# Adaptive-layernorm block on 8 cores: the second 512-column piece of w1 multiplied in three passes in all four blocks, in another order

**Profiler page.** The page is one execution under the profiler, slowest core; times in us unless marked ns, Lnnn a source line. Parts: engine busy times, 40 slices in busy tenths (PEclk is TensorE's granted clock), DMA queues, the critical chain, the costliest instruction groups (busy, mean ns, idle before and its releaser), DMA issues.

```text
span 110.5 us, 2352 instructions; the slowest of 8 cores (109.1 to 110.5 us)
## 1 busy us (share of the span) xinstructions
PE 104.4 (94%) x867; PEld 75.5 (68%) x867; DVE 75.6 (68%) x196; ACT 73.4 (66%) x126; POOL 66.2 (60%) x64
## 2 busy tenths in 40 slices
PE   6998899999999999999999999999999999999980
PEld 3433575868898887566567677886557667988980
DVE  2818727999979664599979973364573999973042
ACT  4934877594378799998799978998756952503000
POOL 7940078598499989744799999298309369000000
PEclk9999999999999999999999999999999999999999
DMA  1989999999999999999868574699800039990011
GB/s 58 190 278 327 328 318 308 292 268 288 251 240 341 168 203 387 381 277 320 284 177 228 139 266 129 255 242 304 258 9 0 0 34 160 207 168 0 6 47 47
DMA packets 14615, 22.61 MB, mean 205 GB/s; under 512 B 2118, under 2 KB 5446, under 8 KB 14604
## 3 DMA queue, kind: packets, MB, share of 16 engines
q1 hardware_dynamic: 13616, 20.63, 64.0%
q0 software_dynamic: 832, 1.69, 9.2%
q10 hardware_dynamic: 156, 0.14, 0.5%
HBM read 22.19 MB, written 0.26 MB: 203 GB/s over the span
## 4 chain that ended last, share of the span: by engine, by line
PE 54%; DVE 15%; POOL 10%; ACT 9%; DMA 6%; issue 3%; SPq 1%; DVEq 0%; ACTq 0%
PE ps L1640 6%; POOL rot L543 6%; DMA xk<-in_x_keys 6%; PE ps L1591 5%; PE ps L1450 5%; PE ps L1416 5%; PE ps L1382 5%; POOL wq_lo L537 4%; ACT kt L729 3%; PE ps L1484 3%; DVE h_lo L945 3%; DVE wq_lo L962 3%; PE ps L1219 2%; PE ps L1196 2%; PE ps L393 2%
## 5 line engine op out<-in xcount | busy, mean ns | idle before, releaser
L537 POOL TENSOR_TENSOR wq_lo<-wq_raw,wq_hi 128x512 fp32r<-128x512 f32 x9 | 13.3, 1491 | 8.6 <-ACT wq_hi L677 8.5
L393 PE MATMUL ps<-wq_hi,h_lo 128*128 128x512 f32 x36 | 15.6, 432 | 0.1
L395 PE MATMUL ps<-wq_hi,h_hi 128*128 128x512 f32 x36 | 14.2, 394 | 0.0
L394 PE MATMUL ps<-wq_lo,h_hi 128*128 128x512 f32 x36 | 14.1, 391 | 0.0
L1298 PE MATMUL ps<-twos 128*128 128x512 f32 (+2 forms) x22 | 10.5, 627 | 1.6 <-DVE twos L869 1.1
L772 ACT ACTIVATE probs<-ps 128x512 f32<-128x512 f32 (+1 forms) x16 | 10.9, 703 | 1.2 <-PE ps L1428 0.8
L624 POOL TENSOR_TENSOR w_lo<-w,w_hi_later 128x512 fp32r<-128x512 f32 (+1 forms) x8 | 7.8, 998 | 5.6 <-DVE h_lo L1104 4.6
L1022 DVE CUSTOM_DVE_ANT_0 masked<-ps,mask_late 128x512 bf16<-128x512 f32 x16 | 10.5, 688 | 0.8 <-PE ps L1382 0.7
L1298 PEld LDWEIGHTS ps<-twos 128*128 128x128 f32 x22 | 4.6, 228 | 7.3 <-issue 4.9
L1382 PE MATMUL ps<-kt,qt 128*128 128x512 f16 (+1 forms) x32 | 9.1, 328 | 0.4 <-ACT v_sb L746 0.2
L552 POOL TENSOR_TENSOR wm<-wm 128x512 f32<-128x512 f32 x5 | 7.1, 1430 | 3.8 <-ACT wm L672 3.5
(11 more groups left out here) (171 smaller groups left out, 268.2 us busy)
## 6 DMA issues: line engine op xcount, KB each, us to landing
wm<-in_wmod SPq DMA_DIRECT2D x4, 1024.0 KB, 9.8
w<-in_w1t SPq DMA_DIRECT2D x3, 1024.0 KB, 10.0
w<-in_w2t SPq DMA_DIRECT2D x3, 1024.0 KB, 8.9
wm<-in_wmod SPq DMA_DIRECT2D x4, 512.0 KB, 9.2
wq_raw<-in_qkv_w SPq DMA_DIRECT2D x2, 1024.0 KB, 12.0
xk<-in_x_keys SPq DMA_DIRECT2D x4, 256.0 KB, 6.4
wq_raw<-in_qkv_w SPq DMA_DIRECT2D x4, 256.0 KB, 9.0
ow<-in_out_w SPq DMA_DIRECT2D x1, 1024.0 KB, 12.2
```

What stands on the lines that cost most here:

```text
L393: eng.matmul(out_ap, l_lo, r_hi, start=k == 0, stop=False, skip_group_check=True)
L394: eng.matmul(out_ap, l_hi, r_lo, start=False, stop=False, skip_group_check=True)
L395: mm = eng.matmul(out_ap, l_hi, r_hi, start=False, stop=k == len(lhs) - 1, skip_group_check=True)
L537: pool.tensor_tensor(wq_lo[:, n, k, :], wq_raw[:, n, k, :], wq_hi[:, n, k, :].bitcast(F32), ALU.subtract).then_inc(s_wql_pool, 1)
```

**Old kernel.**

| what | value |
|---|---|
| time, median of 3 runs | 112.61 us (112.55 to 113.03) |
| the profiled execution | 112.29 us, its span on the slowest core 110.5 us |
| spans of the 8 cores | 109.1 to 110.5 us, granted TensorE clock 0.996 to 1.0 |
| TensorE matmul busy | 104.4 us (94%) |
| VectorE, ScalarE, GpSimd busy | 75.6, 73.4, 66.2 us |
| chain that ended last, by engine | PE 54%, DVE 15%, POOL 10%, ACT 9%, DMA 6% |

**Reference program.**

```python
def _L0_ffn_ref(x, c1_w, c2_w, w1, w2t):        # x: (2, 512, 512), w1: (1792, 512), w2t: (1792, 512)
    inter = xf @ c1_w.T @ c2_w.T
    blk = inter.reshape(B * T, n_blocks, SPARSITY)
    idx = jnp.argmax(blk, axis=-1) + jnp.arange(0, INTER, SPARSITY)
    w1_g = w1[idx]
    w2_g = w2t[idx]
    h = jax.nn.relu(jnp.einsum('bkm,bm->bk', w1_g, xf))
    out = jnp.einsum('bk,bkm->bm', h, w2_g)
...
h = _layernorm(x, axis=-1) * (1 + ca) + sa
x = x + ga * _L0_attn_ref(h, ...)
h = _layernorm(x, axis=-1) * (1 + cb) + sb
x = x + gb * _L0_ffn_ref(h, ...)
```

**Change tried.** The second piece (n = 1) is split in all its blocks and runs in the order k = 2, 3, 1, 0. `SPLIT_W1` has twelve entries instead of ten: (0,2), (0,3), (1,2), (1,3), (2,2), (2,3), (1,1), (1,0), (3,0) to (3,3). ScalarE's first batch of eight highs so ends with (1,1) and (1,0) where it ended with (3,0) and (3,1), which join (3,2) and (3,3) in its second batch; GpSimd makes the lows (1,1) and (1,0) behind (2,3), ahead of the DMAs for `w2_lo`.

```diff
-        WHOLE_W1 = [(n, k) for n in range(NP - 1) for k in range(KB // 2)]
-        SPLIT_W1 = [(n, k) for n in range(NP) for k in range(KB) if (n, k) not in WHOLE_W1]
+        WHOLE_W1 = [(n, k) for n in (0, 2) for k in range(KB // 2)]
+        SPLIT_W1 = [(n, k) for n in range(3) for k in range(KB // 2, KB)] + [(1, 1), (1, 0)] + [(3, k) for k in range(KB)]
+        W1_ORDER = [range(KB), (2, 3, 1, 0), range(KB), range(KB)]
...
-        def three_passes(eng, out_ap, lhs, rhs, ks):
+        def three_passes(eng, out_ap, lhs, rhs, ks, first=0, last=KB - 1):
...
-                eng.matmul(out_ap, l_lo, r_hi, start=k == 0, stop=False, skip_group_check=True)
+                eng.matmul(out_ap, l_lo, r_hi, start=k == first, stop=False, skip_group_check=True)
                 eng.matmul(out_ap, l_hi, r_lo, start=False, stop=False, skip_group_check=True)
-                mm = eng.matmul(out_ap, l_hi, r_hi, start=False, stop=k == len(lhs) - 1, skip_group_check=True)
+                mm = eng.matmul(out_ap, l_hi, r_hi, start=False, stop=k == last, skip_group_check=True)
...
-            def units(n, ks=range(KB)):
+            def units(n, ks=None):
                 at, cols = PIECES[n]
+                ks = ks or W1_ORDER[n]
...
-                                      [(w1_hi(n, i), w1_lo[n][:, i, :]) for i in range(KB)], [k])
-                if ks[-1] == KB - 1:
+                                      [(w1_hi(n, i), w1_lo[n][:, i, :]) for i in range(KB)], [k], W1_ORDER[n][0], W1_ORDER[n][-1])
+                if ks[-1] == W1_ORDER[n][-1]:
                     mm.then_inc(s_hp, 1)
```

**Estimate beforehand.** The prediction took TensorE's nearly gapless matmuls from 85.7 us on to set the end. It summed 112.61 us less 0.33 us saved on two blocks to 112.28 us, and predicted 112.3 us, range 111.9 to 112.75 us.

**Effect.** About level: a run takes 0.36% less time than it did.

The changed kernel takes 112.33 us (median of 21 runs, 111.71 to 112.77) against 112.68 us for the kernel before, run beside it (21 runs, 112.14 to 113.09). The medians are 0.35 us apart; the ratio is 0.9964 with a 95% interval of 0.9948 to 0.9979.

What follows compares the result with a forecast made beforehand.

Steps and rivals of the forecast that it cites:

- That TensorE sets the end without a gap: From 85.7 us on the chain of waits is almost only back-to-back matmuls, so what TensorE is spared shortens the kernel.
- The price of the passes: Piece 1 on TensorE: two whole blocks take 1.72 us, two split ones 1.39 us, so three passes save 0.33 us.
- That the lows arrive in time: GpSimd's lows (1,1) and (1,0) ready at 86.9 and 88.1 us; TensorE asks at 88.4 and 89.1 us.
- That the DMAs for w2_lo and the lows of piece 3 hardly move: DMAs move from 87.35 to 88.1 us, ending at 90.7; piece 3's lows waited for marks until 90.86 us anyway.
- That ScalarE's larger second batch just fits: Before the second modulation: batch grows by 0.71 us against 0.82 us idle, leaving 0.1; a miss costs a tenth or two.
- The named way to a slower kernel: GpSimd and VectorE hinder each other, 85.6 to 88.1 us; lows taking twice 1.25 us give 113.8 us; slower by over 0.5%: 0.09.

**Why the prediction held, and where its rival was half right.**

The prediction gave 112.3 us, in a range of 111.9 to 112.75 us, and no difference by half a per cent as the likeliest; measured were 112.33 us against 112.68 us, ratio 0.9964 (0.9948 to 0.9979). The saving was put at 0.33 us; the medians differ by 0.35 us and the changed stretch of the trace by 0.36 us. The main cause of the gain is what it named: TensorE alone sets the end of this stage, and a block in three passes holds it for 0.69 us where a whole f32 product holds it for 0.86 us. Two blocks save 0.35 us: TensorE's stretch from the first split pass of piece 0 to the first sum with w2 took 9.54, 9.88 and 10.24 us with none, two and four blocks of piece 1 whole and everything else as in the change.

- **That TensorE sets the end without a gap** held. This stretch went from 9.90 to 9.54 us, and what follows stayed at 12.37 us on every core: nothing was given back. With the added work of ScalarE and GpSimd kept but two blocks multiplied whole, the stretch was 9.88 us and the time ratio, in the longer of two comparisons, 1.0005 (0.9988 to 1.0023), in the shorter 0.9981 (0.9963 to 0.9998). The mean span of the eight cores, which scatters less than the slowest one's, was 0.05 and 0.08 us below that of the kernel before in the two, against 0.42 us with the change. With four blocks whole the ratio was 1.0045 (1.0016 to 1.0073) and the stretch 10.24 us, the same step of 0.35 us once more.
- **The price of the passes**, 1.72 us for two whole blocks against 1.39 us for two split ones, was read from the chain of waits, where each matmul counts by how much it moves the end. The mean duration of a record would have misled: a pass of 512 columns lasts 0.39 us in the timeline, because records overlap, but moves the end by 0.23 us. A whole block is two records of 0.59 us, and so by durations 1.18 us would have stood against three times 0.39, or 1.17 us: no gain at all.
- **That the lows arrive in time** held: the last low was forecast for 88.1 us and ended at 87.94 us, in an execution that was 0.16 us ahead at this stage, and 1.0 us before TensorE multiplied that block. It rests on the order of the blocks. With the order 0, 1, 2, 3 and all else as in the change, TensorE waited 1.1 us for the same low and the kernel took 112.9 us against 112.13 us before on that chip, ratio 1.0077 (1.0048 to 1.0106): the three passes without the new order would have made the kernel slower.
- **That the DMAs for w2_lo and the lows of piece 3 hardly move** held: the lows of piece 3 started at 91.03 us instead of 90.86 us, still behind VectorE's marks. In an execution 0.16 us ahead that is 0.33 us later, which is what VectorE's slowed multiply lost, and not the DMAs.
- **That ScalarE's larger second batch just fits** held: 0.20 us of idle time was left where 0.1 us was forecast. The prediction left out that the first batch grows as well, by 0.43 us, for two highs of 512 columns in place of two of 256. That this cost nothing was luck as far as the prediction goes: ScalarE stood idle for 1.14 us behind that batch before and for 0.71 us after.
- **The named way to a slower kernel, GpSimd and VectorE hindering each other, was half there.** VectorE was hindered and GpSimd was not. The pair of f16 multiplies that runs beside a new low took 1.09 us instead of 0.75 us, and went back to 0.75 us when the two lows were held until the multiplies were done. The prediction had put the cost on GpSimd's lows; it fell on VectorE, whose own path to TensorE it did not look at. VectorE's masked units of piece 0 used to be ready 1.0 us before TensorE transposed them; with the change it was 0.3 us (ready at 91.55 us, transposed from 91.86 us on). The 0.34 us that the multiplies lost fit in, but they and the 0.36 us that TensorE gained took most of that room, and a second loss of this size would have delayed the transposes (an estimate from these records). When the lows met the marks instead, that is, the comparison that marks the kept units, GpSimd was slowed as well, 2.94 us for two lows instead of 2.51 us. The Trainium skill, in SBUF — State Buffer, "Who interferes with whom", states that a VectorE instruction with two SBUF inputs and a GpSimd instruction that reads SBUF exclude each other, and that whichever issues first makes the other wait. The traces agree: the multiply and the marks read two SBUF tensors and were stretched beside a low. The comparison of the scores with the block maxima (one input in PSUM) kept 1.29 us for its pair beside the lows of the changed kernel, and the reduction behind the multiplies (one input) kept 1.27 us with the held low running beside it.

The gap between the 112.68 us measured for the kernel before and the 112.61 us that the sum started from is scatter between executions. Of the 0.5 us between the slowest core's spans in the two profiles, 0.36 us is the stretch and 0.16 us was there before the stretch began.

**What to carry to other kernels.**

Where one engine runs without a gap, price its work by the chain of waits and not by record durations, and then ask of each new input whether it is there when it is asked for, and of each operation that will run beside the new work whether it slows and how much room it has. Moving more work onto idle engines paid here because the blocks whose parts are made last are also used last; with the same work in the old order the stretch was 1.0 us longer than before the change (10.91 against 9.90 us), with the new order 0.36 us shorter. To verify a gain of a third of a per cent, compare the length of the changed stretch on all cores: it was the same to 0.04 us where the time of the slowest core scattered by half a microsecond and more. For the whole kernel the mean span of the eight cores is steadier than the slowest one's.

**What the runs showed of the hardware.**

- A stop of TensorE costs more than its wait. The first pass behind a wait moved the end by 0.50 to 0.51 us instead of 0.23 us, so the wait of 1.1 us with piece 1 in the order 0, 1, 2, 3 cost 1.37 us, and two waits, 2.15 us together, in the kernel that held the two new lows back until VectorE's multiplies were done cost 2.70 us. The records split the 0.28 us: 0.16 us is overlap, as a pass lasts 0.39 us but the next one starts after 0.23 us, and the wait is counted from the end of the record before it; 0.11 us is that the pass behind the first one starts after 0.34 us instead of 0.23 us.
- After those two waits the granted clock fell to 0.50 on four of the eight cores (1.2 of 2.4 GHz), in the matmuls from about 90.5 to 94 us, and cost them 1.6 to 1.7 us more. Ahead of it TensorE had waited for 1.45 and 0.70 us; after the single wait of 1.1 us in the kernel with the old order the stretch was alike on all cores (10.9 to 11.0 us), so the clock fell on none. Why it fell on these four was not settled: all eight had waited alike, 1.43 to 1.46 us and 0.70 to 0.72 us. This is one execution.
- An f16 multiply of 128x512 on VectorE that met a GpSimd subtraction took 0.76 us instead of 0.42 us and ended 0.29 us after the subtraction did. In the changed kernel this was hidden, with 0.3 us to spare; in one with VectorE on the chain it would not be (argued, not run).
